# Stacks of bf16 parts: from a scratch in DRAM to writes from SBUF to SBUF

**Trace summary.** How to read it: one execution, slowest core, us unless ns; L and a number is a source line. 1 busy time by engine, 2 the same in 40 slices (tenths; PEclk the granted TensorE clock), 3 DMA queues, 4 the chain that set the end, 5 groups by cost and what they waited for, 6 DMA issues and landing times.

```text
span 631.6 us, 9856 instructions
## 1 busy us (share of the span) xinstructions
PE 530.3 (84%) x3080; PEld 319.6 (51%) x3080; DVE 344.0 (54%) x803; ACT 256.9 (41%) x574; POOL 90.5 (14%) x145
## 2 busy tenths in 40 slices
PE   4188679898989989889888898989876887999995
PEld 3066547455745645565464565546332233555552
DVE  2651432654563674556367355636608206899984
ACT  1222022353345345335534542452440343566553
POOL 2121120102111210211020022100000002011202
PEclk9789665899999999999999998899886558999999
DMA  2737442523445353444545443351053000000001
GB/s 73 171 118 160 117 110 74 123 76 102 122 119 141 82 125 95 106 111 110 127 110 128 105 109 87 81 123 37 1 142 113 1 0 1 0 13 13 26 14 39
DMA packets 63172, 53.78 MB, mean 85 GB/s; under 512 B 42660, under 2 KB 57260, under 8 KB 63148
## 3 DMA queue, kind: packets, MB, share of 16 engines
q1 hardware_dynamic: 63148, 53.48, 33.8%
HBM read 32.44 MB, written 20.82 MB: 84 GB/s over the span
## 4 chain that ended last, share of the span: by engine, by line
PE 62%; DVE 16%; issue 7%; ACT 6%; DMA 5%; POOL 2%; SPq 2%; DVEq 1%; ACTq 0%; POOLq 0%
PE ot L584 9%; PE pj L477 7%; PE ot L558 7%; PE sc L577 6%; PE pj L468 6%; DVE max_x L980 4%; PE mx L526 4%; PE mx L622 4%; PE pj L606 3%; PE pj L486 2%; PE sc L732 2%; PE pj L459 2%; PE ot L732 2%; PE sc L544 2%; ACT p_cross L813 2%
## 5 line engine op out<-in xcount | busy, mean ns | idle before, releaser
L980 DVE TENSOR_REDUCE max_x<-mx 100x1 f32<-100x361 f32 x256 | 121.6, 524 | 36.1 <-PE mx L526 36.1
L813 ACT ACTIVATE p_cross<-sc 128x400 f32<-128x400 f32 (+1 forms) x192 | 89.9, 501 | 63.5 <-PE sc L577 61.0
L526 PE MATMUL mx<-kx_stack,qx_stack 96*100 96x361 bf16 x256 | 80.3, 360 | 12.8 <-DVE max_x L980 12.3
L577 PE MATMUL sc<-qx_stack,kx_stack 98*128 98x400 bf16 (+1 forms) x192 | 68.0, 374 | 12.7 <-DMA qx_stack<-mx_parts 5.5
L584 PE MATMUL ot<-p_cross,vx_sb 128*32 128x400 f32 (+1 forms) x384 | 59.4, 578 | 0.0
L558 PE MATMUL ot<-p_self,v_sb 100*32 100x100 f32 x512 | 55.2, 261 | 3.2 <-ACT p_self L807 3.0
L807 ACT ACTIVATE p_self<-sc 100x400 f32<-100x400 f32 x64 | 31.4, 501 | 62.5 <-PE sc L547 62.4
L558 PEld LDWEIGHTS ot<-p_self,v_sb 100*32 100x32 f32 x512 | 42.2, 114 | 18.0 <-issue 15.3
L577 PEld LDWEIGHTS sc<-qx_stack,kx_stack 98*128 98x128 bf16 (+1 forms) x192 | 20.4, 112 | 60.5 <-ACT p_cross L813 30.4
L526 PEld LDWEIGHTS mx<-kx_stack,qx_stack 96*100 96x100 bf16 x256 | 32.2, 135 | 31.5 <-DVE max_x L980 28.1
L974 DVE TENSOR_REDUCE max_s<-mx 100x4 f32<-100x400 f32 x64 | 33.1, 570 | 11.5 <-PE mx L512 10.9
(11 more groups left out here) (144 smaller groups left out, 878.0 us busy)
## 6 DMA issues: line engine op xcount, KB each, us to landing
ctxT_sb<-ctxT_dram SPq DMA_DIRECT2D x16, 361.0 KB, 4.2
q_stack<-qs_dram SPq DMA_DIRECT2D x8, 600.0 KB, 5.5
k_stack<-ks_dram SPq DMA_DIRECT2D x8, 600.0 KB, 4.7
qx_stack<-qx_dram SPq DMA_DIRECT2D x8, 600.0 KB, 5.0
kx_stack<-kx_dram SPq DMA_DIRECT2D x8, 541.5 KB, 6.6
qs_dram<-q_parts SPq DMA_DIRECT2D x16, 150.0 KB, 2.9
ks_dram<-k_parts SPq DMA_DIRECT2D x16, 150.0 KB, 3.5
qx_dram<-qx_parts SPq DMA_DIRECT2D x16, 150.0 KB, 3.0
```

Source lines behind the costliest of these rows:

```text
L526: nc.tensor.matmul(mx[n][:S, :T], qx_stack[1 - odd][:KROWS, h, b * S:(b + 1) * S], kx_stack[1 - odd][:KROWS, h // R, b, :], start=True, st ...
L577: nc.tensor.matmul(sc[n][:TROWS[j], :RS].rearrange("p (r s) -> p r s", r=R), kx_stack[1 - odd][:KM, g, b, j * 128:j * 128 + TROWS[j]], qx_ ...
L813: nc.scalar.activation(p_cross[:rows, u, :], sc[n][:rows, :RS], ACT.Exp, scale=SCALE).then_inc(sc_free[n], 1)
L980: nc.vector.reduce_max(max_x[:, b, h:h + 1], mx[n][:S, :T], AX.X).then_inc(mx_free[n], 1)
```

**Starting point.**

| what | before |
|---|---|
| time, median of 3 runs | 621.58 us (621.37 to 625.87) |
| span of the profiled execution | 631.6 us |
| TensorE matmul busy | 530.3 us (84% of the span) |
| VectorE busy | 344.0 us (54%) |
| ScalarE busy | 256.9 us (41%) |
| GpSimd busy | 90.5 us (14%) |
| DMA packets, bytes | 63172, 53.78 MB |
| DMA, share of 16 engines' span | 33.8% (queue q1) |
| HBM read, written | 32.44 MB, 20.82 MB |

**Reference program.**

```python
x = x + attn(layernorm(x), Wq, Wkv, Wo)                # softmax(q k^T / 4, causal) v, 16 heads of 16
x = x + xattn(layernorm(x), ctx, Wq, Wk, Wv, Wo)       # 16 query heads, 4 key heads, 361 keys
hidden = layernorm(x) @ W1 + b1                         # 1024 wide
imag   = w_imag * sin(phases + 0.1 * hidden)
hidden = hidden + (cos(phases) * w_real + sin(phases) * w_imag) * imag * 0.1
x = x + relu(hidden) @ W2 + b2
```

**Change tried.** The scratch tensors in DRAM are gone. For each of the six terms one DMA writes the 16 rows of a stack straight from the parts in SBUF, the terms of the high part as soon as that part is ready, then those of the middle and the low one. The parts are laid out part by part, and heads are kept in the order of the stack (head modulo 8, head divided by 8), which changes the indices of the matmuls and maxima but not their sizes. The stack of q is written before the first cross maxima of a pass are sent, once the self attention has left the buffer, and that of k after them. The waits are on one semaphore for each stack. The rows of -1 are set once by GpSimd and not by VectorE.

```diff
-Q_RUNS = ((0, 3, 0, True), (3, 2, 0, True), (5, 1, 0, False))
-K_RUNS = ((0, 3, 0, False), (3, 2, 1, False), (5, 1, 2, False))
+Q_TERMS = ((0, 3, 5), (1, 4), (2,))
+K_TERMS = ((0, 1, 2), (3, 4), (5,))
+HT = H // KT
...
-        q_parts = sb("q_parts", [128, KT, 3, N], BF16)
+        q_parts = sb("q_parts", [128, 3, KT, N], BF16)
...
-        q_stack = sb("q_stack", [128, H, N], BF16)
+        q_stack = sb("q_stack", [128, HT, KT, N], BF16)
...
-            def parts_to_dram(name, parts, dram, runs):
-
-                for at, blocks, part, up in runs:
-                    for m in range(dram.shape[0]):
-                        src = parts[:, m, part:part + blocks, :] if up else parts[:, m, part:part + 1, :].broadcast_to([parts.shape[0], blocks, parts.shape[3]])
-                        sp.dma_start(dram[m, at:at + blocks].rearrange("t p s -> p t s"), src).then_inc(parts_out[name], 16)
-
-            def stack(dst, dram, name, p, done):
-
-                wait(parts_out[name], WRITTEN * dram.shape[0] * (p + 1))
-                sp.dma_start(dst[:KROWS], dram.rearrange("m t (d h) s -> (t d) m (h s)", d=HD)).then_inc(done, 16)
...
+            def stack(name, p, dst, parts, terms, made):
+
+                heads = dst[:KROWS].rearrange("p h m n -> p h (m n)")
+                for part, ready in enumerate((high_ready, mid_ready, low_ready)):
+                    wait(ready[name], made)
+                    for t in terms[part]:
+                        sp.dma_start(heads[t * HD:(t + 1) * HD], parts[:, part].rearrange("p m n -> p (m n)")).then_inc(stack_in[name], 16)
...
                 if on("self", i):
-                    wait(low_ready["kx"], PAIR * (i + 1))
-                    wait(cross_stacks_in, STACKED * i)
-                    parts_to_dram("kx", kx_parts[:G * HD].rearrange("p t b n -> p t (b n)").unsqueeze(1), kx_dram, K_RUNS)
+                    stack("kx", i, kx_stack[odd], kx_parts[:G * HD], K_TERMS, PAIR * (i + 1))
                     if on("next", i):
                         load_ctx(i + 1)
                 if on("next", i):
-                    wait(low_ready["q"], i + 2)
-                    parts_to_dram("q", q_parts, qs_dram, Q_RUNS)
-                if on("cross", i):
-                    send_cross_maxima(i, 0, qx_stack[1 - odd])
-                if on("next", i):
-
-                    wait(low_ready["k"], i + 2)
-                    parts_to_dram("k", k_parts, ks_dram, K_RUNS)
                     if on("self", i):
                         wait(ot_free, ot_uses("self", i, 1) + 1)
-                    stack(by_tile(q_stack), qs_dram, "q", i + 1, self_stacks_in)
-                    stack(by_tile(k_stack), ks_dram, "k", i + 1, self_stacks_in)
+                    stack("q", i + 1, q_stack, q_parts, Q_TERMS, i + 2)
+                if on("cross", i):
+                    send_cross_maxima(i, 0, qx_stack[1 - odd])
+                if on("next", i):
+                    stack("k", i + 1, k_stack, k_parts, K_TERMS, i + 2)
...
                 if on("self", i):
-
-                    wait(low_ready["qx"], i + 1)
-                    parts_to_dram("qx", qx_parts, qx_dram, Q_RUNS)
-                    stack(by_tile(qx_stack[odd]), qx_dram, "qx", i, cross_stacks_in)
-                    stack(kx_stack[odd][:].rearrange("p g b n -> p (g b n)").unsqueeze(1), kx_dram, "kx", i, cross_stacks_in)
-
+                    stack("qx", i, qx_stack[odd], qx_parts, Q_TERMS, i + 1)
...
+                if on("first", i):
+                    pool.wait_ge(low_ready["k"], 1)
+                    for n, stack in enumerate((k_stack, *kx_stack)):
+                        nc.gpsimd.memset(stack[KROWS:KM], -1.0).then_inc(rows_set, 1)
+                        pool.wait_ge(rows_set, n + 1)
```

More of the change, by code:

```diff
@@ L120, in sem @@
             return ctx.enter_context(nc.semaphore(name))
[L125 to L128, removed]
         ident_sb = sb("ident_sb", [128, 128])
@@ L160, in decoder @@
         ctxT_sb = sb("ctxT_sb", [128, KT, PAIR, T])
-        q_parts = sb("q_parts", [128, KT, 3, N], BF16)
-        k_parts = sb("k_parts", [128, KT, 3, N], BF16)
-        qx_parts = sb("qx_parts", [128, KT, 3, N], BF16)
+        q_parts = sb("q_parts", [128, 3, KT, N], BF16)
+        k_parts = sb("k_parts", [128, 3, KT, N], BF16)
+        qx_parts = sb("qx_parts", [128, 3, KT, N], BF16)
         kx_parts = sb("kx_parts", [G * HD, 3, PAIR, T], BF16)
@@ L168, in decoder @@
         kx_rest = sb("kx_rest", [G * HD, PAIR, T])
-        q_stack = sb("q_stack", [128, H, N], BF16)
-        k_stack = sb("k_stack", [128, H, N], BF16)
-        qx_stack = [sb(f"qx_stack{n}", [128, H, N], BF16) for n in range(2)]
+        q_stack = sb("q_stack", [128, HT, KT, N], BF16)
+        k_stack = sb("k_stack", [128, HT, KT, N], BF16)
+        qx_stack = [sb(f"qx_stack{n}", [128, HT, KT, N], BF16) for n in range(2)]
         kx_stack = [sb(f"kx_stack{n}", [128, G, PAIR, T], BF16) for n in range(2)]
@@ L175, in decoder @@
         vx_sb = sb("vx_sb", [128, PAIR, TT, G, VW])
-        max_s = sb("max_s", [S, H, PAIR])
-        max_x = sb("max_x", [S, PAIR, H])
+        max_s = sb("max_s", [S, HT, KT, PAIR])
+        max_x = sb("max_x", [S, PAIR, HT, KT])
         ms_parts = sb("ms_parts", [H * PAIR, 2, S], BF16)
@@ L189, in decoder @@
         oT_x = sb("oT_x", [128, KT, N])
-        xn3 = qx_stack[0][:S].rearrange("p h n -> p (h n)").bitcast(F32)[:, :QB * D].rearrange("p (b d) -> p b d", d=D)
-        x2b = qx_stack[1][:S].rearrange("p h n -> p (h n)").bitcast(F32)[:, :QB * D].rearrange("p (b d) -> p b d", d=D)
+        xn3 = qx_stack[0][:S].rearrange("p h m n -> p (h m n)").bitcast(F32)[:, :QB * D].rearrange("p (b d) -> p b d", d=D)
+        x2b = qx_stack[1][:S].rearrange("p h m n -> p (h m n)").bitcast(F32)[:, :QB * D].rearrange("p (b d) -> p b d", d=D)
         x3T = outT_s
@@ L202, in decoder @@
         z_sb = p_self[:, :4, :]
-        stack_f32 = q_stack[:].rearrange("p h n -> p (h n)").bitcast(F32).rearrange("p (f n) -> p f n", n=NTOK)
+        stack_f32 = q_stack[:].rearrange("p h m n -> p (h m n)").bitcast(F32).rearrange("p (f n) -> p f n", n=NTOK)
         act_sb = [p_self[:, 4 + f, :] for f in range(4)] + [stack_f32[:, f, :] for f in range(4)]
-        fin = k_stack[:S].rearrange("p h n -> p (h n)").bitcast(F32)[:, :QB * D].rearrange("p (b d) -> p b d", d=D)
+        fin = k_stack[:S].rearrange("p h m n -> p (h m n)").bitcast(F32)[:, :QB * D].rearrange("p (b d) -> p b d", d=D)
         mx = [ctx.enter_context(nc.psum_tensor(f"mx{n}", [128, 512], F32)) for n in range(3)]
@@ L247, in decoder @@
         low_ready = {n: sem(f"{n}_low") for n in split}
-        parts_out = {n: sem(f"{n}_out") for n in split[:4]}
-        self_stacks_in = sem("self_stacks_in")
-        cross_stacks_in = sem("cross_stacks_in")
+        stack_in = {n: sem(f"{n}_stack_in") for n in split[:4]}
+        rows_set = sem("rows_set")
         maxima_in = {n: sem(f"{n}_in") for n in ("self_max", "cross_max0", "cross_max1")}
@@ L277, in decoder @@
         NATTN, NFFN = 3, 3
-        STACKED = 16 * 2
-        WRITTEN = 16 * len(Q_RUNS)
+        STACKED = 16 * NTERM
+        NROWS = 3
         SENT = 16 * 2
@@ L344, in load_ctx @@
                                  ctxT[bass.ds(PAIR * p + b, 1)].rearrange("o (k p) t -> p (o k) t", p=128)).then_inc(ctx_in, 16)
-            def parts_to_dram(name, parts, dram, runs):
-                for at, blocks, part, up in runs:
-                    for m in range(dram.shape[0]):
-                        src = parts[:, m, part:part + blocks, :] if up else parts[:, m, part:part + 1, :].broadcast_to([parts.shape[0], blocks, parts.shape[3]])
-                        sp.dma_start(dram[m, at:at + blocks].rearrange("t p s -> p t s"), src).then_inc(parts_out[name], 16)
-            def stack(dst, dram, name, p, done):
-                wait(parts_out[name], WRITTEN * dram.shape[0] * (p + 1))
-                sp.dma_start(dst[:KROWS], dram.rearrange("m t (d h) s -> (t d) m (h s)", d=HD)).then_inc(done, 16)
-            def by_tile(stack):
-                return stack[:].rearrange("p (m h) s -> p m (h s)", m=KT)
+            def stack(name, p, dst, parts, terms, made):
[4 more added lines that the diff above has]
+                        sp.dma_start(heads[t * HD:(t + 1) * HD], parts[:, part].rearrange("p m n -> p (m n)")).then_inc(stack_in[name], 16)
             def body(i, odd):
@@ L377, in body @@
                 if on("next", i):
-                    wait(low_ready["q"], i + 2)
-                    parts_to_dram("q", q_parts, qs_dram, Q_RUNS)
+                    if on("self", i):
+                        wait(ot_free, ot_uses("self", i, 1) + 1)
+                    stack("q", i + 1, q_stack, q_parts, Q_TERMS, i + 2)
                 if on("cross", i):
@@ L382, in body @@
                 if on("next", i):
-                    wait(low_ready["k"], i + 2)
-                    parts_to_dram("k", k_parts, ks_dram, K_RUNS)
-                    if on("self", i):
```

(47 more changed lines are left out.)

**Outcome.** Change in run time: +1.1%.

| what | before | after |
|---|---|---|
| time, median | 623.73 us (621.37 to 631.88, 4 runs) | 633.16 us (626.29 to 634.32, 4 runs) |
| ratio of after to before | | 1.0112, 95% interval 1.0058 to 1.0165 |
| span of the profiled execution | 631.6 us | 631.7 us |
| TensorE matmul busy | 530.3 us | 527.2 us |
| DMA packets, bytes | 63172, 53.78 MB | 39236, 34.60 MB |

The account below looks back on a forecast made before the run. TensorE, busy 84% of the span, was taken to bound the kernel. Gains of 8 and 3.6 us less 3.5 us for later cross maxima gave about 8 us off 621.6: 614 us, range 605 to 625.

Parts of the forecast that it names:

- Three waits of TensorE: Whole run before the change: 14.0 us for the first k_stack, 5.5 us for cross maxima, 4.1 us for self maxima.
- The gain at the start: First k_stack with one landing fewer, 7 to 9 us, and self maxima not queued behind stack loads, up to 3.6 us.
- the first term: Wait for the first k_stack: one transfer in place of two and part of the issues saved, 7 to 9 us.
- The second: Waits for the self maxima: no longer queued behind two big stack loads, up to 3.6 us saved.
- the delay of the cross maxima: Each pass: q_stack writes queue ahead of the first cross maxima, 0 to 1 us later in seven passes, middle 3.5 us.
- the figure of 0.5: Issue time in us per q_stack write, taken from the scratch stores; about 3 us for six.
- The other side: Writes into 16 partitions at half rate, maxima 3 to 5 us late in seven passes: about 640 us; slower by over 1%: 0.21.

**Why the prediction was wrong.**

**The main cause.** The changed kernel is 1.1% slower because SyncE issues the six q_stack writes ahead of the first cross maxima of a pass. These maxima reach their stack about 2 us later, TensorE waits 2.65 us for them and not 0.6 us, and then works part of the next 16 us at 1.2 GHz. With that one order undone and all else of the change kept, the kernel took 614.79 us, 18.4 us less than the changed kernel and a ratio of 0.9858 (0.9793 to 0.9924) to the kernel before, and its passes came back from 57.96 to between 54.06 and 55.58 us. With the first cross maxima sent behind six other DMAs in the old kernel, which builds its stacks through DRAM, it took 638.92 us.

**What was right: where the change acts.** Three waits of TensorE were named, for the first k_stack, the cross maxima and the self maxima, and these three moved most; no other moved by more than 1.7 us. In the repeated passes nothing came of the bytes saved, as this implied: HBM traffic fell from 53 to 15 MB, and with the order undone a pass took 54.06 us, against 54.07 us before.

**The gain at the start: about right in sum, partly by luck.** Forecast were 8 us for one landing in place of two and 3.6 us for self maxima that no longer queue behind two stack loads. The first matmuls on the stacks start 5.7 us earlier (26.18 against 31.90 us), so the first term was taken too high. The second came in full: the waits for the self maxima fell from 4.1 to 0.5 us. That the first cross maxima were sent 11.5 us earlier (105.39 against 116.91 us), just the 11.6 us forecast, is in part the clock of these two traces, 0.84 against 0.78 up to there, which the forecast did not have. The runs without the profiler put the gain at about 9 us: the ratio of 0.9858 with the order undone is 8.9 us of 623.73 us, with an interval from 4.7 to 12.9 us.

**The step that failed: the delay of the cross maxima.** The forecast had the six issues end just where the maxima are sent, at half a microsecond each, and so 0 to 1 us of later transfer a pass, 3.5 us in all. Measured were 3.9 us a pass, in three terms. The issues took 3.83 us, 0.64 each; the figure of 0.5 came from stores into DRAM and was not the price of these writes. So SyncE was busy for 1.1 us after the first part of the maxima was ready, and with the gap behind its last issue they went out 1.2 us later after their transpose than before. The transfer itself took 0.84 us longer from sending to scores, which lies within the forecast. The third term, 1.84 us, was missing altogether: what TensorE's clock does after a wait. (At 282.86 us TensorE was not already waiting, as the forecast read it; its wait of 0.61 us ended there. Either way a later transfer counts in full.) The number of passes was off too: q_stack is written ahead of cross maxima in six passes, not seven. From the first sending in these six to that of the seventh pass the trace has 342.13 us in place of 324.05 us; it is 18.1 us and not six times 3.9, because the clock had fallen in two of the six before as well (stretches of 14.56 and 16.30 us in place of 13.23). The runs without the profiler agree with these 18.1 us: with the order undone they are 18.4 us shorter. Against them stand the 11.5 us won in the same two traces, and the 6.6 us left lie near the measured ratio (1.1% of 623.73 us are 7.0 us).

**How the clock is known to be a term of its own.** With twelve useless matmuls in the wait and the maxima as late as in the changed kernel, the stretch from the sending of the first cross maxima to the next sending went from 15.91 to 13.69 us, the granted clock from 0.79 to 1.00, and the time to 621.81 us. So of the 3.9 us a pass, 2.2 were clock and 1.7 were lateness. The Trainium skill describes in "TensorE: Matmul & The Clock Gate", section "HAM oscillation — how this bites in real kernels", a loop whose TensorE waits for a DMA in each turn, long enough for its clock to fall, so that every turn starts at the low clock. The trace agrees: all six such stretches of the changed kernel show 0.78 or 0.79, here behind waits of 2.63 to 2.99 us.

**The other side was named, by the wrong mechanism.** The forecast had a slower outcome at 640 us, from writes into 16 partitions at half the rate. The late maxima in each pass came true; but they were late first by the time of issuing, and the transfers gave 0.84 us. The Trainium skill says in "DMA: Bandwidth & Descriptors", section "Issuing engines are not separate DMA queues", that the time to initiate a DMA is usually small relative to the DMA itself. For one of these writes the trace agrees, with 0.64 us of issue and a median of 3.5 us to landing; the six of a stack add up to 3.83 us of issue, where the old kernel loaded the whole stack with a single issue of 0.32 us.

**What stays open.** How the 2 us of lateness divide between issue and queue was read from the trace of one pass and not tried by itself. Why the clock falls in some passes behind a wait of 0.6 us and not in others is not settled: the kernel with the order undone shows 0.88 in one pass and 1.00 in the next, behind 0.64 and 0.62 us. In the last of the six passes the kernel before shows 0.79 though TensorE did not wait for the first cross maxima at all.

**What to carry to other kernels.**

When transfers are moved in a queue that one engine issues in a fixed order, look first at the small transfer behind them that an engine is already waiting for, and send that one ahead. Price the issues by the same form of DMA, and count them: here six small ones cost 3.83 us of issue time and one large one 0.32 us. Where TensorE waits longer, add what its clock may lose behind the wait; here that was about as much as the wait.

**What the runs showed of the hardware.**

- Issuing a DMA cost SyncE 0.32 us for a load of a whole stack, 0.50 us for a store of parts into DRAM, and 0.64 us for a write of 100 KB into 16 partitions from SBUF to SBUF, as six in a row show (3.83 us).
- TensorE can lose about as much by the clock as by the wait: a wait longer by 2.0 us was followed by a stretch longer by 1.84 us, and filling the wait with discarded matmuls gave 2.2 us a pass back.
